# A routed 3x3 convolution: weight indices kept and loaded as bytes instead of 32-bit words

### What does this kernel compute?

```python
x = x + unpatchify(conv_moe(patchify(group_norm(x))))   # x: [32, 32, 32, 32] float32, NCHW
...
feat    = patched.mean(axis=(2, 3))                     # patched: [B*5*5, 32, 10, 10]
logits  = feat @ Wg + bg                                # 8 experts
probs   = softmax(logits)
routing = one_hot(argmax(logits), 8) * probs
outs    = relu(conv3x3(patched, Wexp[e]) + bexp[e])     # for each expert e
combined = einsum('ne,encij->ncij', routing, outs)
```

### What does the change do?

The index becomes the pair's number from 0 to 63, written as an unsigned byte. The constants, the added number and the clamp are divided by 192 to match. The loads read 25 bytes each, and each copy multiplies its register by 192 to get the column.

```diff
-        IDX = [sb(f"IDX{u}", [1, INDICES], i32) for u in range(2)]
+        IDX = [sb(f"IDX{u}", [1, INDICES], u8) for u in range(2)]
...
             return nc.values_load_multi_w_load_instructions(
-                IDX[g % 2][0:1, at:at + count], [engine.engine], min_val=0, max_val=(E * E - 1) * PAIR,
+                IDX[g % 2][0:1, at:at + count], [engine.engine], min_val=0, max_val=E * E - 1,
...
                     last = nc.gpsimd.tensor_copy(WS[:, at % RING, ACT_PAIRS + i, :],
-                                                 WP[:, bass.ds(index[i], PAIR)])
+                                                 WP[:, bass.ds(index[i] * PAIR, PAIR)])
...
-                nc.vector.tensor_scalar(IDX[g % 2][:], pick_bank[0:1, 8:8 + INDICES], float(E * (E + 1) * PAIR),
-                                        float((E * E - 1) * PAIR), ALU.add, ALU.min).then_inc(index_ready, 1)
+                nc.vector.tensor_scalar(IDX[g % 2][:], pick_bank[0:1, 8:8 + INDICES], float(E * (E + 1)),
+                                        float(E * E - 1), ALU.add, ALU.min).then_inc(index_ready, 1)
...
-                    last = nc.scalar.copy(WS[:, at % RING, i, :], WP[:, bass.ds(index[i], PAIR)])
+                    last = nc.scalar.copy(WS[:, at % RING, i, :], WP[:, bass.ds(index[i] * PAIR, PAIR)])
...
-            c[b * NP + n, C_PAIR + at] = PAIR * (1 if b % 2 else E)
+            c[b * NP + n, C_PAIR + at] = 1 if b % 2 else E
```

More of the change, by code:

```diff
@@ L48, in build @@
 def build(nc, x, wgs, wtab, ones, consts, out):
-    fp32, i32 = mybir.dt.float32, mybir.dt.int32
+    fp32, u8 = mybir.dt.float32, mybir.dt.uint8
     ALU, ACT, AX = mybir.AluOpType, mybir.ActivationFunctionType, mybir.AxisListType
```

### What did one profiled run look like?

One profiled execution on the slowest core, in us unless ns is written; L12 is line 12 of the kernel. 1 busy time (PEld: TensorE's weight loads), 2 busy tenths in 40 slices (PEclk: granted clock), 3 DMA queues, 4 the chain that ended last, 5 costly groups with the idle time before them and its releaser, 6 DMA issues.

```text
span 170.2 us, 11522 instructions
## 1 busy us (share of the span) xinstructions
PE 99.8 (59%) x4894; PEld 93.6 (55%) x4894; DVE 121.2 (71%) x271; ACT 86.8 (51%) x253; POOL 74.5 (44%) x236
## 2 busy tenths in 40 slices
PE   0001317499869539941988169844994399649820
PEld 0001217488758439841977179734984398548710
DVE  4799996049479963999189936996399619992284
ACT  3486247921992079704990199308960780680000
POOL 0392049501970079103950198007910692696000
PEclk9999999879987956995699957995799879999995
DMA  5985599899988998799889998999869978799603
GB/s 193 396 366 236 130 289 392 343 384 323 336 297 239 421 361 294 271 359 393 285 287 317 412 333 286 299 406 361 286 233 390 361 246 291 259 308 318 242 0 123
DMA packets 35537, 51.35 MB, mean 302 GB/s; under 512 B 29280, under 2 KB 29408, under 8 KB 34592
## 3 DMA queue, kind: packets, MB, share of 16 engines
q1 hardware_dynamic: 34224, 40.93, 71.8%
q10 hardware_dynamic: 1296, 10.24, 14.6%
HBM read 16.96 MB, written 14.43 MB: 184 GB/s over the span
## 4 chain that ended last, share of the span: by engine, by line
DMA 31%; ACT 20%; ACTq 17%; DVE 12%; PE 6%; issue 6%; SPq 6%; DVEq 0%
DMA XG<-windows 18%; ACTq L121 15%; ACT WS L461 14%; DMA windows<-WIND 6%; DVE BLK L342 5%; PE conv_bank L538 5%; DMA XG<-XG 5%; SPq L150 3%; DVE BLK L346 3%; DMA XT<-x 2%; ACTq L461 1%; SPq L135 1%; ACT XN L431 1%; ACT WIND L442 1%; DVE YT L335 1%
## 5 line engine op out<-in xcount | busy, mean ns | idle before, releaser
L538 PE MATMUL conv_bank<-XG,WS 128*32 128x64 f32 x4800 | 87.8, 238 | 25.6 <-POOL WS L226 13.6
L538 PEld LDWEIGHTS conv_bank<-XG,WS 128*32 128x32 f32 x4800 | 82.6, 122 | 29.0 <-DMA XG<-XG 17.7
L226 POOL COPY WS<-WP 128x192 f32 x200 | 61.2, 359 | 74.3 <-issue 74.3
L461 ACT COPY WS<-WP 128x192 f32 x200 | 52.1, 352 | 56.5 <-issue 26.1
L521 PE MATMUL logit_bank<-GATE,CONST 128*100 128x8 f32 x40 | 6.4, 270 | 33.2 <-DVE GATE L300 33.2
L521 PEld LDWEIGHTS logit_bank<-GATE,CONST 128*100 128x100 f32 x40 | 5.5, 210 | 34.5 <-DVE GATE L300 18.5
L335 DVE STREAM_TRANSPOSE YT<-conv_bank 128x320 f32<-128x320 f32 x40 | 19.1, 496 | 7.0 <-PE conv_bank L538 7.0
L342 DVE STREAM_TRANSPOSE BLK<-YT 128x1024 f32<-128x1024 f32 x8 | 18.4, 2301 | 1.1
L442 ACT COPY WIND<-XN 128x2500 f32<-128x2500 f32 x6 | 14.3, 2387 | 0.2
L277 DVE TENSOR_SCALAR NEWT<-ROOT,VAR 128x1 f32<-128x1 f32 x8 | 2.2, 272 | 16.8 <-ACT ROOT L423 16.8
L286 DVE TENSOR_REDUCE ROWSUM<-XN 128x136 f32<-128x1360 f32 x8 | 12.2, 1527 | 0.0
(11 more groups left out here) (39 smaller groups left out, 55.2 us busy)
## 6 DMA issues: line engine op xcount, KB each, us to landing
XG<-XG SPq DMA_DIRECT2D x78, 247.5 KB, 3.5
XG<-windows SPq DMA_DIRECT2D x39, 250.0 KB, 4.2
windows<-WIND ACTq DMA_DIRECT2D x7, 1250.0 KB, 8.2
XT<-x SPq DMA_DIRECT2D x8, 512.0 KB, 5.2
out<-XT SPq DMA_DIRECT2D x7, 512.0 KB
XG<-ones SPq DMA_DIRECT2D x1, 1250.0 KB, 9.7
windows<-WIND ACTq DMA_DIRECT2D x1, 750.0 KB, 4.9
XG<-windows SPq DMA_DIRECT2D x3, 200.0 KB, 3.8
```

What stands on the lines that cost most here:

```text
L226: last = nc.gpsimd.tensor_copy(WS[:, at % RING, ACT_PAIRS + i, :], WP[:, bass.ds(index[i], PAIR)])
L461: last = nc.scalar.copy(WS[:, at % RING, i, :], WP[:, bass.ds(index[i], PAIR)])
L538: last = nc.tensor.matmul(o, WS[:, lot, i * 2 + b // 2, column:column + C], taps, start=kx == 0, stop=kx == TAPS - 1)
```

### What were the times without the change?

| what | value |
|---|---|
| time, median of 3 (lowest to highest) | 175.28 us (171.64 to 175.44) |
| the profiled execution | 172.0 us, span 170.2 us |
| DVE, PE, ACT, POOL busy | 121.2, 99.8, 86.8, 74.5 us |
| DMA moved | 51.35 MB, mean 302 GB/s |
| mean granted TensorE clock | 0.876 |

### What was predicted before the run?

ScalarE's chain through the index load was taken as the bound, then DMA: of 27 us saved, 6.6 us kept. From 172.0 us profiled and a 175.28 us median it came to about 168 us, range 162 to 174 us.

### Faster or slower?

Run time went up by 20.3%.

| | kernel before | with byte indices |
|---|---|---|
| time, median (lowest to highest) | 174.13 us (171.64 to 175.44, 4 runs) | 209.14 us (205.72 to 211.15, 4 runs) |
| profiled execution and its span | 172.0 us, 170.2 us | 209.56 us, 207.8 us |
| ratio to before | | 1.203, 95% interval 1.160 to 1.245 |

The change made the kernel 20% slower. Executions of one and the same kernel spread by up to 3.5% here, so only differences well above that are read.

What follows compares the result with a forecast made beforehand.

Steps and rivals of the forecast that it cites:

- the load stands on the path: Mid-kernel, the chain that ended last runs through the index load, copies, exponent, VectorE and next indices; next load 18.8 us later.
- six full turns of the loop: Middle of the kernel: shorter loads take some 4.5 us from ScalarE's chain in each of six turns, 27 us in all.
- the load's price goes by the data fetched: Index loads: price follows bytes, not registers filled; 25 bytes instead of 100 bring long loads to about 2 us.
- the reckoning itself: Long index loads, up to 6.98 us, were reckoned down whole to between a quarter and a third, about 2 us.
- The slower way out: Index loads under DMA traffic: bytes fetched one register at a time add 3 us each; slower by over 2% got 0.08.
- its sum of 190 us: Slower case: each load grows by half or 3 us, and six turns end near 190 us.
- the drain: Kernel's end after 146 us, DMA share 0.59: its load is at 1.74 us already, so it keeps its length.
- the multiplication is nearly free: Address arithmetic of each weight copy: multiplying by 192 costs less than 1 us per turn, most of it hidden.
- the DMA engines would cap a gain: Middle turns: DMA busy for 0.94, so 18.8 us shrinks to at most 17.7 us; 1.1 us a turn, 6.6 us in all.
- the forecast's 2 us loads: Middle of the kernel: long index loads were to take about 2 us with 25 bytes instead of 100.

### Why was the prediction wrong?

**The main cause.** The index loads into registers became longer, and they stand in the loop that sets the pace. A turn of that loop is one group of images: ScalarE loads 25 indices and makes 25 weight copies and an exponent, and VectorE finishes its work on a group and writes the next indices. A load of 25 neighbouring 32-bit words took 1.7 to 2.0 us at the two ends of the kernel and 5.0 to 7.0 us between; the load of 25 bytes took 7.9 to 8.0 us and 10.0 to 12.3 us. In the six turns from the second load to the last, ScalarE's loads grew by 29.6 us and the turns by 29.4 us. The cause isn't the byte as such: int32 indices left as they were but placed at every second word gave the same loads (7.9 to 12.0 us) and 207.2 us, halfwords without any multiplication 209.2 us. With the pair's number kept as neighbouring words and everything else as in the changed kernel, the time was 172.2 us. So what is shown is that a load of neighbouring 32-bit words is cheap and one of narrower or spaced elements dear. That neighbouring words are fetched several at a time, and anything else one register at a time, fits all runs but is an inference, as is about four words to a read: 25 words load in the time of seven bytes. No trace shows the fetches.

**That the load stands on the path: right, but it wasn't the only path.** The prediction said that the chain runs through the index load, the copies, the exponent, VectorE's work and the next indices. After the change one turn still takes 11.7 us outside the load (11.8 us before), and all growth of the six turns is in the load. Before, however, the chain that ended last held ScalarE's loads for 15% of 170.2 us, about 25 of their 41.1 us, and ran through transfers for 31%; the forecast counted six full turns of the loop.

**That the load's price goes by the data fetched: wrong, and this step failed the prediction.** It said that 25 bytes instead of 100 would bring the long loads to about 2 us. They went to 10 to 12 us. Seven neighbouring words, 28 bytes and so about the same data, loaded in 1.2 to 1.3 us at the ends and 3.3 to 5.3 us between. The same runs refute the reckoning itself: it let the whole price of a long load fall with the data, and even this short load kept 2 to 4 us that it hasn't at the ends. The prediction had noted that its rows couldn't tell bytes from registers, and yet let the whole forecast rest on bytes. Nothing in the profile before had a load of another size or type. The slower way out that it named, bytes fetched one register at a time, is what fits the runs; being slower by over 2% got only 0.08, and its sum of 190 us was short because 3 us more per load in six turns was too little: the loads grew by 5.2 us on average (82.8 - 41.1 us over eight). Nor did the drain keep its length, as the prediction had it: its load grew from 1.7 to 8.0 us, and the stretch from that load on from 26.0 to 30.5 us.

The Trainium skill, "Runtime: NRT & Kernel Launch", section "Instruction fetch mechanics", says of register loads from HBM that they cost about 200 ns per register even in bulk; by that, as an estimate, 25 registers take 5 us whatever their type. These traces, of loads from SBUF, agree for bytes in that the price goes roughly by the register, with 0.32 us each for 25 (7.95 us) and 0.24 to 0.29 us each for seven (1.71 to 2.01 us); for neighbouring words they don't, with 0.08 us per register (1.95 us over 25).

**That the multiplication is nearly free: right.** With the indices as words and the multiplication kept, the address step of a copy grew from 37 to 46 ns and the time was 172.2 us, ratio 1.002 (0.989 to 1.015).

**That the DMA engines would cap a gain: right in kind, and the gain left over was too large.** The prediction allowed 1.1 us a turn, 6.6 us in all, for shorter loads. Seven neighbouring words per load instead of 25, shared by the 25 copies, took 15 us out of ScalarE's loads, and the time was 171.8 us, ratio 0.997 (0.987 to 1.008): no gain clear of the noise, with a DMA share of 0.97 to 1.02 in the middle and transfers as the chain there. So loads that had shrunk as forecast would probably not have brought 168 us either; the forecast's 2 us loads themselves were not run. A DMA share of 0.94 wasn't 6% of slack. The chain through ScalarE and the transfers were nearly equal in length before; shortening the first gave nothing to be measured, and lengthening it by 4.9 us a turn (29.6 us of loads in six turns) cost all of it, 29.4 us.

### What carries over to other kernels?

Keep indices that engines load into registers as 32-bit words side by side, and do the scaling afterwards if it is wanted; packing them narrower, or leaving gaps, made a load of 25 registers four times as long, 8 us instead of 2 us, at the two ends of this kernel. When a price is read from rows of one size and one type only, let the other reading of what it depends on weigh as much as the favoured one. When a chain and the DMA engines are nearly even, as here, expect little from a gain on the chain and a loss at its full size: 15 us less of loads gave nothing to be measured, and 29.6 us more in six turns cost 29.4 us.

### What was not expected of the hardware?

The same load of 25 words took 1.95 us at the start, 6.98 us in the middle and 1.74 us in the drain. That isn't a matter of how busy the DMA engines were as a whole. The stretches of the kernel before in which these loads lie (us, PE, PEld, DVE, ACT, POOL, PEclk, DMA share, GB/s):

```profile
21.00:24.00 3.00, 0.00 (x0) 0.00 (x0) 2.93 (x7) 0.56 (x3) 0.43 (x2) 1.00 1.08 265
53.00:61.00 8.00, 4.32 (x246) 3.93 (x244) 7.79 (x20) 0.54 (x3) 0.49 (x2) 0.92 0.98 366
144.00:146.00 2.00, 1.67 (x120) 1.53 (x112) 2.00 (x9) 0.00 (x0) 0.00 (x0) 1.00 0.93 221
```

What sets the middle one apart is ScalarE's own transfer, the write of the windows to DRAM (1250 KB, queue q10), queued at 52.35 us, 1.0 us before the load. The queues in the middle stretch (packets, MB, share of 16 engines):

```profile
q1 hardware_dynamic: 1053, 1.65, 60.1%
q10 hardware_dynamic: 144, 1.28, 38.1%
```

In the stretches at 21 and 144 us q10 has no packet. So it is in all seven traces: the 29 loads of ScalarE and GpSimd during which q10 moved nothing are the short ones of their kind, and the 83 others the long ones. With the words multiplied by 192, GpSimd's second load ran before the write began and took 1.79 us, at a DMA share of 0.97. No run moved the write away from the load, so that it is the cause isn't shown.

The added time doesn't go by the number of reads: in the middle, 7 bytes took 3.8 to 5.4 us, 7 words 3.3 to 5.3 us, 25 words 5.0 to 7.0 us (4.0 to 5.5 us in the kernel that multiplies them by 192) and 25 bytes 10.0 to 12.3 us, each some 2 to 5 us more than at the ends. Which part of a load is held up was not tried.
